# A fused perceiver block on 8 cores: the experts' exponentials move into the scores' PSUM bank, and the next maximum moves ahead of the later gates

## The chip, the cores and the metric

The kernel runs on the 8 cores of one Trainium2 chip. Each core works on its own share of the tokens, and the metric is the device time in microseconds of the slowest core. The engines are called by the profile's short names: PE is the matrix engine (TensorE), DVE is VectorE, ACT is ScalarE, POOL is GpSimd, and SP issues most of the DMAs.

## What is computed

The reference is one perceiver block, three residual stages over x of shape (64, 32, 256):

```
x = x + cross_attention(layernorm(x), context)        # 16 heads, 257 keys
x = x + linear_attention(layernorm(x), projections)   # 16 heads, random features
x = x + mixture(layernorm(x))                         # 16 heads, 8 experts, then a feed-forward
```

The change lies in the mixture stage alone. Its attention is

```
gv, go = gate(x, Wsel_v), gate(x, Wsel_o)             # sigmoid, kept for the 2 best of 8 experts
v   = einsum('bsd,bhse,hedp->bhsp', x, gv, Wv)
att = softmax(einsum('bhsp,bhtp->bhst', rope(q), rope(k)) / sqrt(64))
o   = einsum('bhst,bhtp->bhsp', att, v)
out = einsum('bhsp,bhse,hepd->bsd', o, go, Wo)
```

The softmax is what the change touches: its row maximum, the scores with the maximum taken off, the exponentials, their row sum, the reciprocal of it, and the product.

## The kernel before, in words

`mixture_attention` (from L1354) runs on each core over its own two tiles of 128 tokens. The 16 heads are taken in quarters of four. A step u = 2q + t is one quarter q of heads on one tile t, so there are 8 steps, 0 to 7, and each has four heads, h = 0 to 3; n = 4u + h counts the heads. Every engine has its own program, an instruction stream in an order written out by hand (`step` for POOL, ACT, DVE and PE), and the streams meet only at semaphores. Nothing is planned at run time: what stands first in a stream runs first, and a waiting instruction holds up all that stands behind it on that engine.

For each head, PE projects the values of all experts (`project_v`, L1892) into one of two PSUM banks, DVE multiplies them by the gates and sums over experts (`gate_v`, L1758 and L1762), PE forms the attention's output (`sum_v`, L1902), ACT copies it (L1612), POOL multiplies it by the output gates (`gate_o`, L1545), PE turns that (`turn_o`, L1910), ACT rounds it (`round_o`, L1616), DVE takes the rest (`split_o`, L1766), and PE multiplies by the output weights (`project_out`, L1922), three heads behind the projection.

The softmax of a step works on a 128x128 block for four heads and four batches. `softmax_front(u)` on DVE has the row maximum (L1741) and the subtraction (L1743); both read the scores, columns 0 to 127 of the PSUM bank `mo_sbank`. `exps(u)` on ACT (L1603) reads `mo_shifted` and writes `mo_exped`, both in SBUF; it is ACT's first instruction of step u. `softmax_back(u)` on DVE has the sum (L1748), the reciprocal (L1750) and the product `mo_att` (L1752), whose operands `mo_exped` and `mo_inv_sum` are both in SBUF; it comes at h = 0 of step u. PE turns the result (`turn_att`, L1883) before the last quarter of `project_out` of h = 0, into columns 128 to 255 of the same bank. The queries and keys of the two tiles of the next quarter are projected in the odd steps (`project_qk`, L1852), rotated by DVE (`rope_products`, L1734) and POOL (`rotate`, L1539).

Weights are split into a rounded part (ACT) and the rest of it. `split_wo` (L1442) and `split_wv` (L1437) are that second half for a head's output and value weights, two SBUF inputs of 128x1024 each, done by POOL or by DVE according to the head: in the last head of steps 2, 4 and 6, for example, both engines have one `split_wo` each. `split_wqk` (L1453) is the same for the queries' and keys' weights, on POOL.

The gates of the first quarter are made before the steps. Those of the other three quarters are made piece by piece on DVE during steps 0 and 1 (`later_gates(n)`, called at every head of quarter 0): a reciprocal at n = 1, 2, 3, then maximum and comparison at n = 3, the choice of the best (L1706, L1708, L1710) at n = 4, of the second best at n = 5 and 6, and the two closing products (L1718, L1720) at n = 7.

DVE's own order within a head is that of L1772 to L1795: rotation products of the next step, `softmax_back` at h = 0, `gate_v`, `split_o`, then the later gates, `split_wo`, and at h = 3 `softmax_front` of the next step; `update_src` (L1770) and `split_wv` follow.

Of the kernel before, what the change touches and what calls it, by code (L numbers as in the profile page):

```python
# [14 lines left out]
P = 128  # L15
BATCH, SEQ, DIM = 64, 32, 256
# [8 lines left out]
BPT = P // SEQ  # L25
# [1328 lines left out]
def mixture_attention(nc, io, g):  # L1354
# [5 lines left out]
    with ExitStack() as ctx:  # L1360
        def sb(name, shape, dt=F32):
            return ctx.enter_context(nc.sbuf_tensor(name, shape, dt))

        def bank(name):
            return ctx.enter_context(nc.psum_tensor(name, [P, 512], F32))
# [11 lines left out]
        same, cross = sb("mo_same", [P, 2, 2 * P]), sb("mo_cross", [P, 2, 2 * P])  # L1377
        qk = sb("mo_qk", [P, 2, 2, 2, P])

        row_max, shifted, exped = sb("mo_row_max", [P, BPT]), sb("mo_shifted", [P, BPT, SEQ]), sb("mo_exped", [P, BPT, SEQ])  # L1380
        row_sum, inv_sum, att = sb("mo_row_sum", [P, BPT]), sb("mo_inv_sum", [P, BPT]), sb("mo_att", [P, BPT, SEQ])
        attT = sb("mo_attT", [P, QHEADS, SEQ])

# [51 lines left out]
        def split_wv(engine, ops, q, h):  # L1435
            engine.wait_ge(wv_rounded, QHEADS * q + h + 1)
            ops.tensor_tensor(wv_lo[:, h], wv_raw[:, h], wv_hi[:, h].bitcast(F32), ALU.subtract).then_inc(wv_split[h % 2], 1)  # L1437


        def split_wo(engine, ops, q, h):  # L1440
            engine.wait_ge(wo_rounded, QHEADS * q + h + 1)
            ops.tensor_tensor(wo_lo[:, h], wo_raw[:, h], wo_hi[:, h].bitcast(F32), ALU.subtract).then_inc(wo_split[h % 2], 1)  # L1442
# [37 lines left out]
        def split_ff_bias(dve, i):  # L1480

            k, at, parts, raw = ((0, 32, g.ff_b1_parts, g.ff_b1_raw), (0, 96, g.ff_b1_parts, g.ff_b1_raw), (1, 32, g.ff_b2_parts, g.ff_b2_raw))[i]
            row = slice(at, at + 1)
            dve.wait_ge(g.ff_biases_rounded, k + 1)
            nc.vector.tensor_tensor(parts[row, :], raw[row, :], parts[row, :].bitcast(F32), ALU.subtract).then_inc(g.ff_biases_split, 1)

        sbank, qkbank, obank = bank("mo_sbank"), bank("mo_qkbank"), bank("mo_obank")
        score, turned_att = sbank[:, 0:P], sbank[:, P:2 * P]
        vbank = [bank(f"mo_vbank{i}") for i in range(2)]
        turned_x = [sbank[:, DIM:], vbank[1][:, 0:DIM]]  # L1490
        gbank = bank("mo_gbank")
# [176 lines left out]
        def _(dve):  # L1668
# [58 lines left out]
            def rope_products(w, part):  # L1727
                if w + part > 0:
                    dve.wait_ge(qk_rotated, w + part)
                dve.wait_ge(qk_projected, w + part + 1)  # L1730
                pair = [P, 2, 2, P]
                both = qkbank[:, :].rearrange("p (s a t) -> p a s t", s=2, a=2)
                for to, rope in ((same, rope_same), (cross, rope_cross)):
                    ins = nc.vector.tensor_tensor(to[:, :, :].rearrange("p a (s t) -> p a s t", s=2), both,  # L1734
                                                  rope[:, :].rearrange("p (s t) -> p s t", s=2).unsqueeze(1).to_broadcast(pair), ALU.mult)
                ins.then_inc(qk_products, 1)

            def softmax_front(u):
                wide = [P, BPT, SEQ]
                dve.wait_ge(scores_ready, u + 1)  # L1740
                nc.vector.tensor_reduce(row_max[:, :], score.rearrange("p (b t) -> p b t", b=BPT), AX_X, ALU.max).then_inc(row_max_ready, 1)  # L1741
                dve.wait_ge(row_max_ready, u + 1)
                nc.vector.tensor_tensor(shifted[:, :, :], score.rearrange("p (b t) -> p b t", b=BPT), row_max[:, :].unsqueeze(2).to_broadcast(wide),  # L1743
                                        ALU.subtract).then_inc(shifted_ready, 1)

            def softmax_back(u):
                dve.wait_ge(exps_ready, u + 1)
                nc.vector.tensor_reduce(row_sum[:, :], exped[:, :, :], AX_X, ALU.add).then_inc(sum_ready, 1)  # L1748
                dve.wait_ge(sum_ready, u + 1)
                nc.vector.reciprocal(inv_sum[:, :], row_sum[:, :]).then_inc(inv_ready, 1)  # L1750
                dve.wait_ge(inv_ready, u + 1)
                nc.vector.tensor_tensor(att[:, :, :], exped[:, :, :], inv_sum[:, :].unsqueeze(2).to_broadcast([P, BPT, SEQ]), ALU.mult).then_inc(att_ready, 1)  # L1752

            def gate_v(u, h):
                n, q, t = QHEADS * u + h, u // OWN, u % OWN
                dve.wait_ge(gates_ready, 1 if q == 0 else 2)
                dve.wait_ge(v_projected, n + 1)
                nc.vector.tensor_tensor(gated_v[:, h % 2].rearrange("p (d e) -> p d e", e=EXPERTS),  # L1758
                                        vbank[h % 2][:, :].rearrange("p (d e) -> p d e", e=EXPERTS),
                                        gate[:, q, t, 0, h].unsqueeze(1).to_broadcast([P, MOE_DIM, EXPERTS]), ALU.mult).then_inc(v_gated, 1)  # L1760
                dve.wait_ge(v_gated, n + 1)
                nc.vector.tensor_reduce(v[:, h], gated_v[:, h % 2].rearrange("p (d e) -> p d e", e=EXPERTS), AX_X, ALU.add).then_inc(v_ready, 1)  # L1762

            def split_o(n, h):
                dve.wait_ge(o_rounded, n + 1)
                nc.vector.tensor_tensor(o_lo[:, h % 2], gbank[:, :], o_hi[:, h % 2].bitcast(F32), ALU.subtract).then_inc(o_split, 1)  # L1766

            def update_src(u, t, par):
                dve.wait_ge(out_done, QHEADS * (u + 1))
                nc.vector.tensor_tensor(g.src[:, t], outbank[par][:, 0:DIM], g.src[:, t], ALU.add).then_inc(src_updated, 1)  # L1770

            def step(q, t, slot, first, last, final):  # L1772
                u = OWN * q + t
                par = slot % 2
                for h in range(QHEADS):
                    n = QHEADS * u + h
                    if par == 1 and h in (1, 2) and not final:
                        rope_products(u + 1, h - 1)
                    if h == 0:
                        softmax_back(u)  # L1780
                    gate_v(u, h)
                    if not (first and h < 2):
                        split_o(n - 2, h)
                    if q == 0:
                        later_gates(n)
                    if t == 0 and not first and h % 2 == 1:
                        split_wo(dve, nc.vector, q, h)
                    if h == 3 and not last:
                        softmax_front(u + 1)
                    if last and h > 0:  # L1790
                        split_ff_bias(dve, h - 1)
                    if h == 3 and not first:
                        update_src(u - 1, (u - 1) % OWN, 1 - par)
                    if t == OWN - 1 and not final and h % 2 == 1:
                        split_wv(dve, nc.vector, q + 1, h)  # L1795

            def later_gates(n):

                if 0 < n < QUARTERS:
                    sigmoids(1, slice(n, n + 1))  # L1800
                if n == 3:
                    find_best(1, 2, sigmoid)
                if n == 4:
                    lowest_of_best(1, 4, first_best)
                if n == 5:
                    take_out_first(1)
                    find_best(1, 8, rest)
                if n == 6:
                    lowest_of_best(1, 10, second_best)
                if n == 7:  # L1810
                    keep_gates(1)
# [442 lines left out]
def build(nc, io, out):  # L2254

    with ExitStack() as ctx:
        def sb(name, shape, dt=F32):
            return ctx.enter_context(nc.sbuf_tensor(name, shape, dt))

        def sem(name):  # L2260
            return nc.alloc_semaphore(name)

        g = Shared(nc, sb, sem)
        ones_set = sem("ones_set")
        with nc.Block() as block:
            @block.vector
            def _(dve):
                nc.vector.memset(g.ones[:, :], 1.0).then_inc(ones_set, 1)
                dve.wait_ge(ones_set, 1)

        before = nc.snapshot_sems()
        perceive(nc, io, g)
        nc.clear_and_free_semaphores(nc.allocated_since(before))
        nc.all_engine_barrier()
        g.src = sb("src", [P, OWN, DIM])
        g.place_feed_forward(sb)
        mixture_attention(nc, io, g)
        feed_forward(nc, io, g, out)
# [84 lines left out]
```

## Time and profile before

| what | value |
| --- | --- |
| time, median of 3 runs | 677.05 us (675.19 to 677.67) |
| the profiled execution's own time | 674.98 us |
| its span, slowest core (core 3) | 673.1 us |
| spans of the 8 cores | 668.5 to 673.1 us |
| mean granted clock of PE, by core | 0.989 to 0.997 |
| share of the span busy: PE, DVE, ACT, POOL | 92%, 69%, 60%, 54% |
| mixture attention on core 3, about | 497 to 651 us |

The span runs from the first to the last instruction of one core; the execution's time is 1.9 us more than the longest span. A matrix instruction overlaps the next, so that a high busy share of PE does not mean that it is at its peak; an idle gap of PE, however, is a true gap. Times in the rows are microseconds from the start of the span of core 3 unless marked ns.

### The profile page before, as it was taken

The numbers are of one execution on the slowest core, as the hardware profiler recorded it, in microseconds if no ns is written. First come the engines' busy times: TensorE is split into PE (matmuls) and PEld (weight loads), VectorE is DVE, ScalarE is ACT, GpSimd is POOL, SyncE is SP. The second block draws the span as 40 slices with busy tenths as digits, with TensorE's granted clock in tenths as the row PEclk, the third lists the DMA queues.
The fourth block names the chain that finished last, engine by engine and source line by source line (L and its number), as shares of the span: only waits on it lengthen the run. The fifth ranks groups of instructions, "written<-read, shape, count | busy, mean of one in ns | idle before, by whom it ended". The sixth has DMA issues, their size and how long they took to land. (4 is left out here: it accounts for less than half of the span.)

```text
span 673.1 us, 23761 instructions; the slowest of 8 cores (668.5 to 673.1 us)
## 1 busy us (share of the span) xinstructions
PE 621.8 (92%) x9729; PEld 558.6 (83%) x9729; DVE 464.1 (69%) x1010; ACT 404.3 (60%) x902; POOL 362.6 (54%) x565
## 2 busy tenths in 40 slices
PE   3979999999999999999999999989787899999996
PEld 2878998989988989989899898977685778888776
DVE  2556766765766656567666675658769998888866
ACT  2667777677676676676767767654552343635451
POOL 5564663663655626447566474525208568686442
PEclk9989999999999999999999999999799899999999
DMA  6252132322322322221121212000047325242000
GB/s 180 47 128 69 45 96 63 82 71 80 85 58 77 94 55 59 50 67 45 51 61 52 61 42 59 13 12 2 2 147 262 109 80 191 90 161 94 2 1 17
DMA packets 42539, 49.85 MB, mean 74 GB/s; under 512 B 24184, under 2 KB 27964, under 8 KB 42432
## 3 DMA queue, kind: packets, MB, share of 16 engines
q1 hardware_dynamic: 42432, 48.33, 24.9%
q8 instruction: 79, 1.29, 0.8%
q14 instruction: 28, 0.23, 0.1%
HBM read 45.94 MB, written 0.33 MB: 69 GB/s over the span
## 5 line engine op out<-in xcount | busy, mean ns | idle before, releaser
L402 POOL TENSOR_TENSOR xa_ctx_lo<-xa_ctx_ring,xa_ctx_hi 128x516 fp32r<-128x516 f32 x64 | 82.4, 1288 | 97.6 <-ACT xa_ctx_hi L539 97.6
L565 ACT ACTIVATE xa_probs<-xa_score,xa_neg_max 128x257 f32<-128x257 f32 x256 | 103.2, 485 | 31.7 <-DVE xa_neg_max L736 31.7
L731 DVE SCALAR_TENSOR_TENSOR xa_kT_lo<-xa_kbank,xa_bk,xa_kT_hi 128x258 fp32r<-128x258 f32 x128 | 61.7, 483 | 52.2 <-ACT xa_kT_hi L552 48.6
L740 DVE COPY xa_probsT<-xa_ptrans 128x512 f32<-128x512 f32 x63 | 43.6, 692 | 73.0 <-PE xa_ptrans L1080 72.6
L1046 PE MATMUL xa_kbank<-xa_ctx_hi,xa_wk_hi 128*128 128x258 f32 x256 | 79.7, 311 | 8.0 <-issue 5.1
L552 ACT ACTIVATE xa_kT_hi<-xa_kbank,xa_bk 128x258 fp32r<-128x258 f32 x128 | 61.6, 484 | 40.7 <-PE xa_kbank L1046 40.1
L736 DVE TENSOR_REDUCE xa_neg_max<-xa_score 128x2 f32<-128x514 f32 x128 | 82.1, 683 | 0.2 <-PE xa_score L1072 0.2
L1080 PE MATMUL xa_ptrans<-ident,xa_probs 128*128 128x128 f32 x508 | 76.2, 272 | 2.3 <-ACT xa_probsT L569 1.6
L1059 PE MATMUL xa_vbank<-xa_wv_hi,xa_ctx_hi 128*128 128x256 f32 x256 | 77.2, 301 | 0.0
L1046 PE MATMUL xa_kbank<-xa_ctx_hi,xa_wk_lo 128*128 128x258 f32 x256 | 73.2, 286 | 0.0
L1046 PE MATMUL xa_kbank<-xa_ctx_lo,xa_wk_hi 128*128 128x258 f32 x256 | 73.0, 285 | 0.0
L1059 PE MATMUL xa_vbank<-xa_wv_hi,xa_ctx_lo 128*128 128x256 f32 x256 | 71.8, 281 | 0.0
L1059 PE MATMUL xa_vbank<-xa_wv_lo,xa_ctx_hi 128*128 128x256 f32 x256 | 71.7, 280 | 0.0
L558 ACT ACTIVATE xa_v<-xa_vbank 128x512 f32<-128x512 f32 x64 | 38.3, 598 | 43.2 <-PE xa_vbank L1059 43.2
L1080 PEld LDWEIGHTS xa_ptrans<-ident,xa_probs 128*128 128x128 f32 x508 | 58.6, 140 | 2.7 <-ACT xa_probsT L569 1.8
L1046 PEld LDWEIGHTS xa_kbank<-xa_ctx_hi,xa_wk_hi 128*128 128x128 f32 x256 | 49.2, 192 | 11.6 <-issue 10.1
L1545 POOL TENSOR_TENSOR mo_gated_o<-mo_o,mo_gate 128x512 f32<-128x512 f32 x32 | 36.6, 1144 | 33.0 <-ACT mo_o L1612 33.0
L1093 PEld LDWEIGHTS xa_vbank<-xa_v,xa_probsT 128*32 128x32 f32 x4096 | 41.3, 110 | 12.0 <-issue 7.9
L427 POOL TENSOR_TENSOR xa_last_part<-xa_v_last_rows,xa_probs 128x68 f32<-128x68 f32 x64 | 20.1, 314 | 57.3 <-issue 47.0
L1093 PE MATMUL xa_vbank<-xa_v,xa_probsT 128*32 128x17 f32 x4096 | 47.4, 186 | 2.4 <-issue 2.2
L1046 PEld LDWEIGHTS xa_kbank<-xa_ctx_lo,xa_wk_hi 128*128 128x128 f32 x256 | 49.6, 194 | 0.0
L1046 PEld LDWEIGHTS xa_kbank<-xa_ctx_hi,xa_wk_lo 128*128 128x128 f32 x256 | 49.3, 192 | 0.0
(373 smaller groups left out, 1811.8 us busy)
## 6 DMA issues: line engine op xcount, KB each, us to landing
xa_ctx_ring<-in_ctxT SPq DMA_DIRECT2D x64, 258.0 KB, 3.0
mo_wv_raw<-in_mo_wv SPq DMA_DIRECT2D x16, 512.0 KB, 4.3
mo_wo_raw<-in_mo_wo SPq DMA_DIRECT2D x16, 512.0 KB, 4.4
xa_o_rows<-xa_o_part SPq DMA_DIRECT2D x248, 8.0 KB, 1.7
xa_v_last_rows<-v_last_dram SPq DMA_DIRECT2D x64, 34.0 KB
mo_wqk_raw<-in_mo_wqk SPq DMA_DIRECT2D x4, 512.0 KB, 5.3
mo_wv_raw<-in_ff_w SPq DMA_DIRECT2D x4, 512.0 KB, 4.0
x<-in_x SPq DMA_DIRECT2D x14, 128.0 KB, 2.6
```

Source lines behind the costliest of these rows:

```text
L402: nc.gpsimd.tensor_tensor(ctx_lo[:, n % CTX_PARTS], ctx_ring[:, n % BPT], ctx_hi[:, n % CTX_PARTS].bitcast(F32), ALU.subtract).then_inc(ct ...
L552: nc.scalar.activation(kT_hi[:, n % 2, c], kbank[c][:, 0:KEY_COLS], ACT.Identity, bias=bk[:, c:c + 1]).then_inc(k_rounded[c], 1)
L558: nc.scalar.activation(v[:, n % 2, :, :, 0:HEAD_DIM], vbank[:, :].rearrange("p (c h d) -> p c h d", c=CH, h=HEADS), ACT.Copy).then_inc(v_c ...
L565: nc.scalar.activation(probs[:, n % 2, gr], score[:, gr, 0:KEYS], ACT.Exp, bias=neg_max[:, gr:gr + 1]).then_inc(probs_ready, 1)
L731: nc.vector.scalar_tensor_tensor(kT_lo[:, n % 2, c], kbank[c][:, 0:KEY_COLS], bk[:, c:c + 1], kT_hi[:, n % 2, c].bitcast(F32), ALU.add, AL ...
L736: nc.vector.tensor_reduce(neg_max[:, 2 * c:2 * c + 2], score[:, 2 * c:2 * c + 2, 0:KEYS], AX_X, ALU.max, negate=True).then_inc(max_ready, 1)
L740: nc.vector.tensor_copy(probsT[:, 1], ptrans[:, :]).then_inc(pT_copied[1], 1)
L1046: ins = nc.tensor.matmul(kbank[c][:, 0:KEY_COLS], w[:, d, feats], part[:, n % CTX_PARTS, d], start=(k == 0), stop=(k == 5))
L1059: ins = nc.tensor.matmul(vbank[:, c * DIM:(c + 1) * DIM], part[:, n % CTX_PARTS, d, keys], w[:, d], start=(k == 0), stop=(k == 5))
L1080: ins = nc.tensor.transpose(area[:, (2 * kc + gr) * P:(2 * kc + gr + 1) * P], probs[:, n % 2, 2 * c + gr, kc * P:(kc + 1) * P], g.ident[:, :])
L1093: ins = nc.tensor.matmul(heads_out[rows, gr], probsT[:, gr // 2, 2 * kc + gr % 2, rows], v[:, n % 2, kc, GROUP_HEADS * gr + j], start=(kc ...
L1545: nc.gpsimd.tensor_tensor(gated_o[:, h % 2].rearrange("p (e d) -> p e d", e=EXPERTS), o[:, h].unsqueeze(1).to_broadcast([P, EXPERTS, MOE_D ...
```

## The change

The tile `mo_exped` in SBUF is gone. The exponentials are written by ACT to columns 256 to 383 of the PSUM bank `mo_sbank`, and `softmax_back` reads them there, for the row sum and for the product. In DVE's order at h = 3, `softmax_front(u + 1)` stands ahead of `later_gates(n)` and of `split_wo`, in place of behind both. No instruction is added or taken away, and no semaphore changes.

```diff
--- before.py
+++ after.py
@@ -1377,7 +1377,7 @@
         same, cross = sb("mo_same", [P, 2, 2 * P]), sb("mo_cross", [P, 2, 2 * P])
         qk = sb("mo_qk", [P, 2, 2, 2, P])
 
-        row_max, shifted, exped = sb("mo_row_max", [P, BPT]), sb("mo_shifted", [P, BPT, SEQ]), sb("mo_exped", [P, BPT, SEQ])
+        row_max, shifted = sb("mo_row_max", [P, BPT]), sb("mo_shifted", [P, BPT, SEQ])
         row_sum, inv_sum, att = sb("mo_row_sum", [P, BPT]), sb("mo_inv_sum", [P, BPT]), sb("mo_att", [P, BPT, SEQ])
         attT = sb("mo_attT", [P, QHEADS, SEQ])
 
@@ -1486,6 +1486,7 @@
 
         sbank, qkbank, obank = bank("mo_sbank"), bank("mo_qkbank"), bank("mo_obank")
         score, turned_att = sbank[:, 0:P], sbank[:, P:2 * P]
+        exped = sbank[:, 2 * P:3 * P].rearrange("p (b t) -> p b t", b=BPT)
         vbank = [bank(f"mo_vbank{i}") for i in range(2)]
         turned_x = [sbank[:, DIM:], vbank[1][:, 0:DIM]]
         gbank = bank("mo_gbank")
@@ -1781,12 +1782,12 @@
                     gate_v(u, h)
                     if not (first and h < 2):
                         split_o(n - 2, h)
+                    if h == 3 and not last:
+                        softmax_front(u + 1)
                     if q == 0:
                         later_gates(n)
                     if t == 0 and not first and h % 2 == 1:
                         split_wo(dve, nc.vector, q, h)
-                    if h == 3 and not last:
-                        softmax_front(u + 1)
                     if last and h > 0:
                         split_ff_bias(dve, h - 1)
                     if h == 3 and not first:
```

## Rows read from the trace of the kernel before

**Rows 1.** Stretch, length, then busy of PE, PEld, DVE, ACT, POOL (count), clock, DMA

```profile
505.00:546.00 41.00, 33.77 (x437) 27.45 (x436) 38.90 (x62) 11.19 (x24) 26.98 (x21) 0.96 0.45 160
530.00:536.00 6.00, 4.15 (x18) 3.79 (x18) 5.90 (x10) 0.00 (x0) 1.59 (x3) 0.72 0.23 81
580.00:614.00 34.00, 34.00 (x403) 28.53 (x402) 29.46 (x47) 16.11 (x29) 25.77 (x17) 1.00 0.37 125
```

**Rows 2.** Waits of PE, 505 to 650 us (total, times, longest)

```profile
PE mo_sbank L1883 <- DVE mo_att L1752: 3.9, 4, 1.5
...
PE mo_qkbank L1852 <- DVE mo_cross L1734: 1.8, 1, 1.8
```

**Rows 3.** Instructions on the exponentials' tile (ns: lowest, median, highest)

```profile
L1752 DVE TENSOR_TENSOR mo_att<-mo_exped,mo_inv_sum x8: 291/790/1954, 508.7 to 631.4; 128x128 f32<-128x128 f32 x8
```

**Rows 4.** VectorE's instructions on the scores' bank, same view

```profile
L1741 DVE TENSOR_REDUCE mo_row_max<-mo_sbank x8: 276/280/292, 507.1 to 629.9; 128x4 f32<-128x128 f32 x8
L1743 DVE TENSOR_TENSOR mo_shifted<-mo_sbank,mo_row_max x8: 291/292/293, 507.5 to 630.2; 128x128 f32<-128x128 f32 x8
```

**Rows 5.** VectorE in order of time, steps 0 and 1 (start, duration)

```profile
519.67 1.29 DVE L1701 TENSOR_TENSOR mo_equal<-mo_sigmoid,mo_top 128x384 f32<-128x384 f32 x1
520.89 0.28 DVE L1741 TENSOR_REDUCE mo_row_max<-mo_sbank 128x4 f32<-128x128 f32 x1
...
521.87 0.29 DVE L1748 TENSOR_REDUCE mo_row_sum<-mo_exped 128x4 f32<-128x128 f32 x1 [0.38 <-ACT mo_exped L1603]
...
522.40 1.95 DVE L1752 TENSOR_TENSOR mo_att<-mo_exped,mo_inv_sum 128x128 f32<-128x128 f32 x1
...
526.19 2.77 DVE L1706 TENSOR_TENSOR mo_ranked<-mo_equal,mo_rank 128x384 f32<-128x384 f32 x1
...
530.51 0.68 DVE L1734 TENSOR_TENSOR mo_same<-mo_qkbank,mo_rope_same 128x512 f32<-128x512 f32 x1
```

**Rows 6.** GpSimd in order of time, same stretch

```profile
518.16 2.39 POOL L1453 TENSOR_TENSOR mo_wqk_lo<-mo_wqk_raw,mo_wqk_hi 128x1024 fp32r<-128x1024 f32 x1
520.51 1.35 POOL L1545 TENSOR_TENSOR mo_gated_o<-mo_o,mo_gate 128x512 f32<-128x512 f32 x1
521.83 2.38 POOL L1442 TENSOR_TENSOR mo_wo_lo<-mo_wo_raw,mo_wo_hi 128x1024 fp32r<-128x1024 f32 x1
...
526.16 2.38 POOL L1437 TENSOR_TENSOR mo_wv_lo<-mo_wv_raw,mo_wv_hi 128x1024 fp32r<-128x1024 f32 x1
...
531.86 1.42 POOL L1539 TENSOR_TENSOR mo_qk<-mo_same,mo_cross 128x256 f32<-128x256 f32 x2 [1.69 <-DVE mo_cross L1734]
```

**Rows 7.** VectorE in order of time, end of step 1

```profile
544.70 0.28 DVE L1741 TENSOR_REDUCE mo_row_max<-mo_sbank 128x4 f32<-128x128 f32 x1
...
545.55 1.22 DVE L1437 TENSOR_TENSOR mo_wv_lo<-mo_wv_raw,mo_wv_hi 128x1024 fp32r<-128x1024 f32 x1
```

**Rows 8.** GpSimd in order of time, end of step 1

```profile
546.79 1.04 POOL L1545 TENSOR_TENSOR mo_gated_o<-mo_o,mo_gate 128x512 f32<-128x512 f32 x1 [4.09 <-ACT mo_o L1612]
```

**Rows 9.** TensorE in order of time: the attention's turns of steps 1, 2, 3, 7

```profile
524.41 0.33 PE L1883 MATMUL mo_sbank<-ident,mo_att 128*128 128x128 f32 x1 [0.77 <-DVE mo_att L1752]
...
548.03 0.33 PE L1883 MATMUL mo_sbank<-ident,mo_att 128*128 128x128 f32 x1 [1.49 <-DVE mo_att L1752]
...
563.63 0.27 PE L1883 MATMUL mo_sbank<-ident,mo_att 128*128 128x128 f32 x1
...
632.30 0.33 PE L1883 MATMUL mo_sbank<-ident,mo_att 128*128 128x128 f32 x1 [1.01 <-DVE mo_att L1752]
```

**Rows 10.** VectorE in order of time, last heads of steps 2 and 6

```profile
559.48 1.29 DVE L1442 TENSOR_TENSOR mo_wo_lo<-mo_wo_raw,mo_wo_hi 128x1024 fp32r<-128x1024 f32 x1
...
626.99 3.00 DVE L1442 TENSOR_TENSOR mo_wo_lo<-mo_wo_raw,mo_wo_hi 128x1024 fp32r<-128x1024 f32 x1
```

**Rows 11.** GpSimd in order of time, last heads of steps 2 and 6

```profile
559.65 3.38 POOL L1442 TENSOR_TENSOR mo_wo_lo<-mo_wo_raw,mo_wo_hi 128x1024 fp32r<-128x1024 f32 x1
...
626.50 2.41 POOL L1442 TENSOR_TENSOR mo_wo_lo<-mo_wo_raw,mo_wo_hi 128x1024 fp32r<-128x1024 f32 x1
```

## The prediction

> **What bounds the kernel now.** I read the busy time by stretch first. From 505 to 546 us, steps 0 and 1 of the mixture, DVE is busy 38.90 of 41 us and PE only 33.77; from 580 to 614 us PE is busy all 34.00 and DVE 29.46 [rows 1]. So DVE bounds the first quarter, where the later gates are made, and PE bounds the rest. Next the waits of PE: in 145 us it stands still for 3.9 us before the turn of the attention, in four places, and once for 1.8 us before the keys' projection, both times for DVE [rows 2]. The four places are steps 0, 1, 2 and 7; the last three waits are 0.77, 1.49 and 1.01 us, and in step 3 (563.63) as in steps 4 to 6 there is none [rows 9]. These and what DVE loses in steps 0 and 1 are all that the change can win.
>
> Why is the product late? Its eight executions take 291 to 1954 ns, median 790, for 128 columns [rows 3]. The subtraction of the same size, whose big input is in PSUM, takes 291 to 293 ns in all eight [rows 4]. The time line tells what the slow ones do: the product of step 1 starts at 522.40 and ends at 524.35, just after GpSimd's split of 521.83, which ends at 524.21 [rows 5, 6]. At 526.19 a comparison of 384 columns does the same against the split of 526.16: it ends at 528.96, 0.42 us after the split's end at 528.54. A DVE instruction with two SBUF inputs waits for the POOL instruction that runs, then goes next. Step 6 shows it with equal partners: DVE's split is reached at 626.99, POOL's runs from 626.50 to 628.91, and DVE's ends at 629.99, 1.08 us later [rows 10, 11]. The order of arrival decides.
>
> **Part 1, the PSUM operand.** The sum moves from an SBUF to a PSUM source. Nearest rows: the maximum of 520.89, from PSUM, takes 0.28 us and the sum of 521.87, from SBUF, 0.29 [rows 5]; I take nothing, ends 0 and 0.03 us. The product takes the subtraction's 292 ns in place of its own and no longer waits for POOL. ACT's exponential now writes PSUM; no row has ACT writing there. I take no change; a tenth of a microsecond either way is the bound, since in steps 2, 4 and 6 a DVE split stands between `softmax_front` and `softmax_back` and covers it. The Trainium skill's page "VectorE: DVE Perf Modes", section "The TRN2 errata", has a rule that speaks against this part: a VectorE instruction with a PSUM source pays 120 cycles of fixed cost against 58 from SBUF. By it sum and product together would be 0.13 us longer in each step, an estimate from that page. The rows of the maximum and the sum, equal within 0.01 us, speak against the rule here, and I go by them.
>
> **Part 2, steps 0 and 1.** At the end of step 0 the scores are ready before DVE gets there. So `softmax_front(1)`, 0.52 us, now runs ahead of the gates' reciprocal. The comparison at 519.67 takes 1.29 us only because POOL's split holds it until 520.55 (518.16 + 2.39), so it ends at 520.96 as before [rows 5, 6]. The exponentials are then long done; the sum starts at 520.89 in place of 521.87, and the product at 521.42, ending at 521.71 in place of 524.35: 2.64 us earlier. PE's 0.77 us wait goes.
>
> The comparison of 526.19 is reached 2.4 us earlier (the rounded output of head 2, which hangs on POOL's product of 520.51 + 1.35 and does not move, costs 0.3 of it), about 523.8. It meets POOL's split of 521.83, waits to 524.21 and ends 0.42 later at 524.63, in place of 528.96: 4.3 us earlier. After the next two gate instructions the rotation products start near 525.9 in place of 530.51, 4.6 us earlier. PE's 1.8 us wait for them goes, and with it the reason for the low granted clock of 0.72 in 530 to 536 us [rows 1, 2].
>
> Not all of it lasts. Between there and the second pair of rotation products, POOL's `gate_o` and its two rotations of 0.7 us each [rows 6] now fall on DVE's next SBUF pairs, two gate instructions and a value-weight split: I put 0.4 us for the rounding that DVE then outruns, 0.3 for `gate_o`, 0.6 for a rotation, 1.3 in all, an estimate by laying the streams against each other. That leaves 3.3 us. Bounds: 4.6 if none collides, 2.2 if one whole POOL split of 2.4 us does. From there to the turn in step 2 both engines keep their distance, and the product there, 0.77 us before (PE's wait for it ended at 548.03), saves 0.48 more. Gain at that turn: 3.3 + 0.5 = 3.8 us. PE still waits there, by about 1 us.
>
> **Part 3, steps 2, 4 and 6.** Here `softmax_front` passes DVE's `split_wo`. In step 2 that split is reached at 559.48, just before POOL's of 559.65. It ends at 560.77, and POOL's, 2.38 us of work, shows 3.38 because it waits [rows 10, 11]. After the change DVE arrives at 560.00. POOL's split begins at 559.65 and, at the 2.41 us of its like in step 6, holds the inputs until 562.06; DVE's ends 1.08 later, at 563.14, in place of 560.77. Behind it stand `update_src` (0.33: 0.85 from 544.70 to 545.55 less the 0.52 of `softmax_front`) [rows 7], sum and reciprocal (0.53 from 521.87 to 522.40) [rows 5] and the product's 0.29; less the 0.07 by which rows overlap, it ends at 564.22, and PE wants it at 563.63 [rows 9]. New wait: 0.64 us, and 0.05 for the restart. Step 4 repeats the pattern. That is 2 x 0.69 = 1.4 us lost. Bounds: nothing, if DVE's split still comes first, and 1.7 each if POOL's takes the 3.38 us that its row shows.
>
> In step 6 POOL is first already. DVE's split ends at 629.99 with or without the change, but `softmax_front` no longer stands behind it, so the product ends near 631.08. PE was free at 631.29 and waited 1.01 us [rows 9]. That wait and its restart go: 1.06 us won.
>
> The weights that these splits make are used a step later, and SP reloads the raw tile only after POOL's own split, so neither PE nor a DMA becomes late. In the odd steps the order ahead of `split_wv` changes only in step 1. What is late next is PE's own work.
>
> **The sum.** 3.8 - 1.4 + 1.1 = 3.5 us. The profiled execution takes 674.98 us, its span 673.1; it would take 671.5. It was faster than the median of the three runs, 677.05, by 2.1 us, which is spread. From the median: 673.6 us.
>
> **Rivals.**
> *POOL wins one more race (chance 0.2).* In step 1, keeping the gates (two products) now stands between `softmax_front` and `split_wv`. Before, that split came 0.85 us after the maximum's start and `gate_o` 2.09 after it (544.70, 545.55, 546.79) [rows 7, 8]. With 1.06 us of gates in between, DVE arrives at 1.91, 0.18 us ahead of POOL. If POOL comes first, DVE loses about 1 us and PE's wait in step 2 grows by it: gain 2.5, 674.6 us. For it: the margin is thin. Against: DVE is ahead by the rows.
> *No reversal in steps 2 and 4 (0.15).* DVE gets its split in first, or PE does not reach the turn early. Then 1.4 us are kept: gain 4.9, 672.2 us. Against: the arrival misses POOL's by 0.3 us.
> *The product still waits for POOL (0.08),* since its second operand stays in SBUF. Part 1 does nothing then; most of part 2 comes from the order alone, but 0.3 us return in step 1, 0.5 in step 2 and 0.1 in steps 3 and 5: gain about 2.5, 674.5 us. Against: the subtraction has the same operands and never waits.
> *Slower: the granted clock falls in the new waits (0.06).* Places: PE's waits ahead of the turns of steps 2, 3 and 5. Price: the stretch of 6 us at 0.72 cost 1.7 us of PE work (0.28 x 6). The point from which it decides is the third such fall: 5.1 - 3.5 = 1.6 us slower, 678.6 us. Against: the waits of 1.49 and 1.01 us are not in a stretch of low clock on the page; the fall comes only where PE had waited several times within 10 us.
>
> **How the numbers follow.** The forecast has 0.51. About 0.5%, 3.4 us, is what a measurement of this kernel can tell from no change, and the forecast of 3.5 sits on that line. Half of its cases and the no-reversal rival give faster, with a little of the others by spread: 0.46. The other half, the lost race and the waiting product give 0.48 within it, and the clock and spread 0.06 slower. The range takes the no-reversal case with half a microsecond of spread at one end, and the lost race with 1.5 us at the other: 671.5 to 676.0.
>
> **What would show it.** Right: eight products of 0.29 us; no wait of PE for the rotation products; the start of step 2's turn, counted from the end of POOL's split of 518.16, 3.8 us earlier than the 27.5 of before; POOL's splits in steps 2 and 4 at 2.4 us and DVE's at 3 us, where before they had 3.4 and 1.3; PE's wait at the turn 0.6 us in steps 3 and 5 and none in step 7. Wrong: products that still vary; DVE's split in the last head of step 2 at 1.3 us; a new low-clock stretch; or step 2's turn earlier by under 2.5 us.

## The result, and the profile after

The changed kernel takes 671.64 us, the median of 4 runs (671.27 to 672.9), against 676.91 for the kernel before: ratio 0.9934, 95% interval 0.9916 to 0.9952. The forecast was 673.6 us in a range from 671.5 to 676.0, so the measured time lies inside it by 0.14 us only. A repeat with more executions, below, gives 673.77 us and 0.9970 (0.9948 to 0.9991). In the last two experiments several cores show a granted clock of 0.94 to 0.95 in most executions, of the kernel before too, so their run times are not used, and rows are of cores at 0.985 or more.

The traces allow a sharper measure than the times, since the cores reach the mixture's first turn 3.8 to 6.3 us apart in every profiled execution. I take the time from the start of step 0's attention turn (L1883 before, L1884 after) to the start of the last addition to `src` on each core, and the median of the eight cores; below it is called the stage. It is 141.08 us before and 138.37 after: 2.7 us shorter, where 3.5 were forecast. What lies ahead of it (505.6 and 506.0 us) and behind it (23.1 in both) did not change.

| from turn to turn, us | 0 to 1 | 1 to 2 | 2 to 3 | 3 to 4 | 4 to 5 | 5 to 6 | 6 to 7 | 7 to the end |
| --- | --- | --- | --- | --- | --- | --- | --- | --- |
| before | 15.41 | 23.70 | 15.60 | 18.23 | 15.52 | 18.24 | 16.68 | 17.69 |
| after | 14.49 | 21.71 | 16.16 | 18.28 | 16.16 | 18.32 | 15.51 | 17.68 |

(Each entry is a median of its own over the cores, so a row does not add up to the stage exactly.) So 2.9 us come from steps 0 to 2, 1.2 are lost in steps 2 and 4, and 1.2 come from step 6. All rows below are of core 3, as before. First the instructions on the scores' bank, the counterpart of [rows 3, 4] (lowest, median, highest in ns):

```profile
L1744 DVE TENSOR_TENSOR mo_shifted<-mo_sbank,mo_row_max x8: 291/292/293, 506.1 to 624.8; 128x128 f32<-128x128 f32 x8
L1604 ACT ACTIVATE mo_sbank<-mo_shifted x8: 281/282/282, 506.4 to 626.3; 128x128 f32<-128x128 f32 x8
L1749 DVE TENSOR_REDUCE mo_row_sum<-mo_sbank x8: 273/280/292, 506.7 to 627.8; 128x4 f32<-128x128 f32 x8
L1753 DVE TENSOR_TENSOR mo_att<-mo_sbank,mo_inv_sum x8: 291/291/292, 507.3 to 628.3; 128x128 f32<-128x128 f32 x8
```

All eight products take 291 or 292 ns now, the subtraction's time. The sum from PSUM has 280 ns as its median, and ACT's exponential, which now writes PSUM, 282, where before it had 312 (311 to 313). Next DVE in order of time in steps 0 and 1, against [rows 5]:

```profile
518.86 1.02 DVE L1702 TENSOR_TENSOR mo_equal<-mo_sigmoid,mo_top 128x384 f32<-128x384 f32 x1
...
520.33 0.29 DVE L1753 TENSOR_TENSOR mo_att<-mo_sbank,mo_inv_sum 128x128 f32<-128x128 f32 x1
...
522.77 0.79 DVE L1707 TENSOR_TENSOR mo_ranked<-mo_equal,mo_rank 128x384 f32<-128x384 f32 x1
...
524.80 0.68 DVE L1735 TENSOR_TENSOR mo_same<-mo_qkbank,mo_rope_same 128x512 f32<-128x512 f32 x1
...
528.11 2.45 DVE L1715 SCALAR_TENSOR_TENSOR mo_rest<-mo_first_best,mo_sigmoid 128x384 f32<-128x384 f32 x1
...
532.79 0.68 DVE L1735 TENSOR_TENSOR mo_same<-mo_qkbank,mo_rope_same 128x512 f32<-128x512 f32 x1
```

and POOL in the same stretch, against [rows 6]:

```profile
517.06 2.40 POOL L1453 TENSOR_TENSOR mo_wqk_lo<-mo_wqk_raw,mo_wqk_hi 128x1024 fp32r<-128x1024 f32 x1
519.41 1.37 POOL L1546 TENSOR_TENSOR mo_gated_o<-mo_o,mo_gate 128x512 f32<-128x512 f32 x1
520.75 2.40 POOL L1442 TENSOR_TENSOR mo_wo_lo<-mo_wo_raw,mo_wo_hi 128x1024 fp32r<-128x1024 f32 x1
...
524.41 0.52 POOL L1567 MEMSET ff_b_raw<- 128x512 f32 x1
524.87 0.52 POOL L1567 MEMSET x<- 64x512 f32 x1
525.37 2.38 POOL L1437 TENSOR_TENSOR mo_wv_lo<-mo_wv_raw,mo_wv_hi 128x1024 fp32r<-128x1024 f32 x1
527.71 1.03 POOL L1546 TENSOR_TENSOR mo_gated_o<-mo_o,mo_gate 128x512 f32<-128x512 f32 x1
528.72 1.42 POOL L1540 TENSOR_TENSOR mo_qk<-mo_same,mo_cross 128x256 f32<-128x256 f32 x2
```

The product of step 1 (520.33 to 520.62) runs while POOL's `gate_o` of 519.41 does, and does not wait for it. The product of 522.77 (with the ranks; the prediction calls it a comparison) meets the split of 520.75 and ends 0.41 us behind it, as forecast. But the instruction of 528.11, the rest of the sigmoid after the best expert is taken out, takes 2.45 us where 0.55 would do. It comes while `gate_o` of 527.71 runs, and waits not for that alone but for both halves of the rotation too: POOL is done at 530.14, and 0.42 later it ends.

PE's turns and waits, against [rows 9]; the last line is step 2's turn on core 4:

```profile
522.40 0.27 PE L1884 MATMUL mo_sbank<-ident,mo_att 128*128 128x128 f32 x1
...
535.45 0.31 PE L1903 MATMUL mo_obank<-mo_v,mo_attT 32*32 32x64 f32 x8 [1.07 <-DVE mo_v L1763]
536.62 0.55 PE L1911 MATMUL mo_gbank<-ident,mo_gated_o 128*128 128x128 f32 x3 [0.86 <-POOL mo_gated_o L1546]
...
544.18 0.27 PE L1884 MATMUL mo_sbank<-ident,mo_att 128*128 128x128 f32 x1
...
560.34 0.33 PE L1884 MATMUL mo_sbank<-ident,mo_att 128*128 128x128 f32 x1 [0.48 <-DVE mo_att L1753]
...
628.65 0.30 PE L1884 MATMUL mo_sbank<-ident,mo_att 128*128 128x128 f32 x1
...
540.47 0.33 PE L1884 MATMUL mo_sbank<-ident,mo_att 128*128 128x128 f32 x1 [1.21 <-DVE mo_att L1753]
```

On core 3 the waits at the turns of steps 1 and 2 are gone, and there is none for the rotation products. In their place PE waits 1.07 us for the gated values and 0.86 for `gate_o` in step 1. The first of the two is due to the 2.45 us: in the kernels below that take these away it does not occur, while the second stays at 0.7. The missing wait at step 2's turn is not DVE's gain but PE's loss: on seven cores PE ran part of step 1 at a low granted clock and came to the turn late. On core 4, whose clock was 1.00 throughout the mixture, PE waits 1.21 us there after the same two waits in step 1 (so do cores 1 and 5 in the repeat), and the turn comes 36.1 us after step 0's. On the others it is 36.1 to 36.6, but for core 5, which was held up in step 0. The turn of step 3 waits 0.48 us, new; that of step 7 does not wait. The reversal of the splits in DVE's rows of steps 2 and 6, against [rows 10]:

```profile
556.08 3.14 DVE L1442 TENSOR_TENSOR mo_wo_lo<-mo_wo_raw,mo_wo_hi 128x1024 fp32r<-128x1024 f32 x1
...
560.00 0.29 DVE L1753 TENSOR_TENSOR mo_att<-mo_sbank,mo_inv_sum 128x128 f32<-128x128 f32 x1
...
625.03 2.47 DVE L1442 TENSOR_TENSOR mo_wo_lo<-mo_wo_raw,mo_wo_hi 128x1024 fp32r<-128x1024 f32 x1
```

and POOL's in step 2, against [rows 11]:

```profile
555.73 2.40 POOL L1442 TENSOR_TENSOR mo_wo_lo<-mo_wo_raw,mo_wo_hi 128x1024 fp32r<-128x1024 f32 x1
```

In step 2 POOL's split comes first and takes 2.40 us (3.38 before), DVE's 3.14 (1.29 before), and the product starts at 560.00, just too late for PE. Last the stretches, columns as in [rows 1]:

```profile
536.00:546.00 10.00, 9.38 (x117) 8.07 (x117) 9.64 (x18) 4.16 (x9) 4.82 (x4) 0.83 0.01 2
...
580.00:614.00 34.00, 33.52 (x393) 28.04 (x392) 30.32 (x44) 15.54 (x30) 24.28 (x18) 1.00 0.38 125
```

PE is no longer busy for all of 580 to 614 us: 0.48 us are the new wait of step 5. And the low granted clock did not go, it moved: the 6 us at 0.72 from 530 are now 10 us at 0.83 from 536, right behind the two waits of step 1. The two cost PE the same 1.7 us of work (0.28 x 6 and 0.17 x 10), but the turn of step 2 came hardly later for it, as core 4 shows.

### The profile page after: what moved, and what is told of

It is laid out like the page before. It is cut to its first block and busy times, and to the rows that moved or that the text cites. A ratio compares the mean times of both kernels' runs of the same rounds, so it can differ in the third digit from the quotient of the medians.

```text
span 671.0 us, 23761 instructions; the slowest of 8 cores (665.7 to 671.0 us)
## 1 busy us (share of the span) xinstructions
PE 621.7 (93%) x9729; PEld 558.7 (83%) x9729; DVE 462.1 (69%) x1010; ACT 404.1 (60%) x902; POOL 360.8 (54%) x565
## 3 DMA queue, kind: packets, MB, share of 16 engines
q8 instruction: 79, 1.29, 0.8%
```

## The experiments

Every stage is the cores' median as above; two more kernels, whose times are not used, stand at the end.

| kernel | stage, us | ratio to before (95%) |
| --- | --- | --- |
| before | 141.08 | 1 |
| changed | 138.37 | 0.9934 (0.9916 to 0.9952) |
| changed, repeated | 138.44 | 0.9970 (0.9948 to 0.9991) |
| operand alone | 139.37 | 0.9968 (0.9950 to 0.9986) |
| order alone | 139.26 | 0.9972 (0.9954 to 0.9990) |
| changed, steps 2 and 4 as before | 136.99 | 0.9955 (0.9934 to 0.9976) |
| changed, rest of the sigmoid earlier | 137.31 | 0.9937 (0.9912 to 0.9962) |
| both of these | 135.68 | 0.9923 (0.9904 to 0.9942) |
| changed, memsets in step 3 | 137.14 | 0.9956 (0.9937 to 0.9975) |

**The changed kernel again.**

> The changed kernel once more. From the turn of step 0's attention to the last addition to src the cores' median was 141.1 us before and 138.4 after, 2.7 us, but the medians of the two kernels' times lay 5.3 us apart. Theory A (only the mixture stage became shorter, the rest is spread of the few executions): ratio 0.996 (0.994 to 0.998), the stage again 138.4 us. Theory B (something ahead of or behind that stage became faster too): ratio 0.992 to 0.994, and a start of the stage 2 to 3 us earlier than before in the cores' median.

Stage 138.44 us, its start at 505.6: theory A. 2.7 of 676 us are a ratio of 0.996, which lies in this interval, from 10 executions, and just outside that of the first measurement, from 4. I take the first ratio's surplus as spread; nothing in the traces accounts for it.

**The operand alone.** The order of before; of the diff only the two hunks that move the exponentials to PSUM:

```diff
-        row_max, shifted, exped = sb("mo_row_max", [P, BPT]), sb("mo_shifted", [P, BPT, SEQ]), sb("mo_exped", [P, BPT, SEQ])
+        row_max, shifted = sb("mo_row_max", [P, BPT]), sb("mo_shifted", [P, BPT, SEQ])
...
+        exped = sbank[:, 2 * P:3 * P].rearrange("p (b t) -> p b t", b=BPT)
```

> Only the exponentials in PSUM, the order as before. Theory A (in step 1 it is the product's wait for POOL that makes DVE late, and the later collisions only depend on when DVE comes free): the comparison of head 4 comes after POOL's weight split of step 0 instead of during the next one, DVE's rest-of-sigmoid again waits out POOL's rotation, so step 2's turn is 2.9 us earlier as in the changed kernel; steps 3 and 5 lose nothing; step 7's wait falls from 1.0 to 0.5 us. Stage 137.7 us, shorter than the changed kernel's 138.4, ratio to before 0.995. Theory C (the order is what wins, the operand saves only the product's own excess where PE waits for it): 0.8 + 0.5 + 0.5 us, stage 139.4 us, ratio 0.9975.

Stage 139.37: theory A falls, C's number holds, by 0.9, 0.3 and 0.5 us for its 0.8, 0.5 and 0.5. The turn of step 1 is 0.9 us earlier, step 2's only 1.2, since in step 1 another wait took back what was won. DVE (core 2), the choice of the best expert:

```profile
522.98 3.66 DVE L1711 TENSOR_TENSOR mo_first_best<-mo_ranked,mo_top 128x384 f32<-128x384 f32 x1
```

and POOL around it:

```profile
522.35 0.52 POOL L1567 MEMSET x<- 64x512 f32 x1
522.84 2.38 POOL L1437 TENSOR_TENSOR mo_wv_lo<-mo_wv_raw,mo_wv_hi 128x1024 fp32r<-128x1024 f32 x1
525.19 1.03 POOL L1546 TENSOR_TENSOR mo_gated_o<-mo_o,mo_gate 128x512 f32<-128x512 f32 x1
```

It reaches POOL's split 0.14 us after its start, and waits for the split and for `gate_o` behind it, until POOL stands idle at 526.22: 3.66 us. Here too DVE did not get in at the next boundary.

**The order alone.** The diff's third hunk only.

> Only the order, the exponentials in SBUF. Theory A: in step 1 the product comes 1 us earlier and waits for POOL's short product only, about 0.3 us; step 2's turn is 2.4 us earlier; steps 3 and 5 lose 0.6 to 0.8 us each, step 7 gains 1.1. Stage 138.9 us, ratio 0.997. Theory C: stage within 0.2 us of the changed kernel's 138.4 less the operand's share, so 139.2 us or more only if the product again waits out a whole split (duration near 2 us in step 1).

Stage 139.26. The product of step 1 takes 0.6 us: theory A, 0.4 us short of the gain that it named. The stage alone would have fitted C too (139.2 or more), but its condition, a product near 2 us, did not occur. Steps 2 and 4 lose 0.8 each, as A said. Operand and order win 1.7 and 1.8 us alone, but 2.7 together: each by itself brings step 1's turn the same 0.9 us forward (14.49 and 14.50 us after step 0's), and that is counted once.

**Steps 2 and 4 as before.**

```diff
-                    if h == 3 and not last:
+                    if h == 3 and not last and u not in (2, 4):
                         softmax_front(u + 1)
...
                         split_wo(dve, nc.vector, q, h)
+                    if h == 3 and u in (2, 4):
+                        softmax_front(u + 1)
```

> The changed kernel, but in steps 2 and 4 the next step's maximum again stands behind DVE's weight split. Theory A (there the maximum in front lets POOL's split go first, and PE waits 0.48 us at the turns of steps 3 and 5): both waits gone, DVE's splits there back at 1.3 us and POOL's at 3.4, stage 137.2 us, ratio to before 0.9945. Theory D (the longer steps 2 and 4 have another cause, such as the PSUM bank): stage stays 138.4.

Theory A, with 1.4 us: stage 136.99, the intervals from turn 2 to 3 and 4 to 5 back at 15.54 and 15.52. DVE's split in step 2 (core 3):

```profile
553.38 1.27 DVE L1442 TENSOR_TENSOR mo_wo_lo<-mo_wo_raw,mo_wo_hi 128x1024 fp32r<-128x1024 f32 x1
```

and POOL's:

```profile
553.52 3.38 POOL L1442 TENSOR_TENSOR mo_wo_lo<-mo_wo_raw,mo_wo_hi 128x1024 fp32r<-128x1024 f32 x1
```

Here DVE comes 0.14 us ahead of POOL, where above it came 0.35 behind, and the loser shows its wait: 1.27 and 3.38, against 3.14 and 2.40.

**The rest of the sigmoid earlier.**

```diff
                 if n == 4:
                     lowest_of_best(1, 4, first_best)
+                    take_out_first(1)
                 if n == 5:
-                    take_out_first(1)
                     find_best(1, 8, rest)
```

> The changed kernel with the rest-of-sigmoid (L1715) one head earlier, at n = 4. In the changed kernel it takes 2.44 us at n = 5, because it waits out POOL's product and both halves of its rotation. At n = 4 POOL only fills memory (two memsets), so it should take 0.55 us. The comparison after the maximum then meets the rotation. Theory E (a DVE instruction gets in at the next POOL boundary, and the 2.44 us were particular to that instruction): comparison 0.9 to 1.1 us, step 2's turn 1.2 to 1.9 us earlier, stage 136.6 to 137.2 us. Theory F (POOL keeps the inputs through that product and both halves, whatever waits): comparison 1.8 to 1.9 us, step 2's turn 1.1 us earlier, stage 137.3 us.

Neither was right whole. DVE (core 3), the comparison and the split behind it:

```profile
528.57 0.79 DVE L1702 TENSOR_TENSOR mo_equal<-mo_rest,mo_top 128x384 f32<-128x384 f32 x1
529.28 1.76 DVE L1437 TENSOR_TENSOR mo_wv_lo<-mo_wv_raw,mo_wv_hi 128x1024 fp32r<-128x1024 f32 x1
```

and POOL's rotation, both halves in one line:

```profile
528.21 1.75 POOL L1540 TENSOR_TENSOR mo_qk<-mo_same,mo_cross 128x256 f32<-128x256 f32 x2
```

The rest takes 0.56 us at n = 4, and the comparison, which meets the first half of the rotation, gets in between the halves, 0.79 us; but the value-weight split behind it then waits for the second half (1.76 us). So DVE does get in at a boundary here, and the gain is F's all the same: step 2's turn 1.1 us earlier, stage 137.31.

**Both together.** The two edits above in one kernel.

> The earlier rest-of-sigmoid together with the order of before in steps 2 and 4. The two lie in different steps, so the gains should add: 1.4 us (steps 3 and 5, measured as stage 137.0) and 1.1 to 1.9 us (step 2's turn): stage 135.4 to 135.9 us, ratio to before 0.992 to 0.993. If the later steps do not pass the gain on, stage 137.0.

Stage 135.68, the sum of both within 0.3 us, 5.4 less than before. Its time, 670.75 us beside 675.86 of the kernel before on the same chip, is the lowest ratio of all, though its interval overlaps with others; the stage tells them apart.

**The memsets later.** In both places where DVE was passed over, POOL had run its two memsets (instructions that only fill a tile with zeros) shortly ahead. So I moved them from step 1 to step 3.

```diff
-                    if q == 0 and t == 1 and h == 0:
+                    if q == 1 and t == 1 and h == 0:
                         for raw in (g.ff_b1_raw, g.ff_b2_raw):
                             ins = nc.gpsimd.memset(raw, 0.0)
```

> The changed kernel with POOL's two memsets (L1567) moved from step 1 to step 3. In step 1, both times that a DVE instruction with two SBUF inputs waited out more than one POOL instruction, the memsets had run shortly before on POOL; in all other places DVE got in at the next boundary. Theory G (the memsets alter who is next): the rest-of-sigmoid at n = 5 waits out one POOL instruction at most, duration under 1.4 us, and step 2's turn is 1 us or more earlier, stage 137.4 us or less. Theory H (they do not): it still waits for both halves of the rotation, 1.8 us or more, less only what POOL is earlier; stage 137.8 to 138.4.

Theory G, with a stage of 137.14. DVE (core 1), the rest of the sigmoid:

```profile
525.38 1.12 DVE L1715 SCALAR_TENSOR_TENSOR mo_rest<-mo_first_best,mo_sigmoid 128x384 f32<-128x384 f32 x1
```

and POOL:

```profile
524.36 1.03 POOL L1546 TENSOR_TENSOR mo_gated_o<-mo_o,mo_gate 128x512 f32<-128x512 f32 x1
525.36 1.74 POOL L1540 TENSOR_TENSOR mo_qk<-mo_same,mo_cross 128x256 f32<-128x256 f32 x2
```

It waits for one half of the rotation and goes in before the other, which shows 1.74 for the pair in place of 1.42. The second pair of rotation products now starts 12.0 us after POOL's split of the queries' and keys' weights (13.3 in the changed kernel), and step 2's turn comes 4.1 us earlier than before. But the streams had also shifted by a microsecond, so this alone did not settle it. The same kernel shows what ends the effect. In step 3, where the memsets now stand (556.28 and 556.75 on core 1), the first DVE instruction with two SBUF inputs behind them is a value-weight split:

```profile
562.20 1.77 DVE L1437 TENSOR_TENSOR mo_wv_lo<-mo_wv_raw,mo_wv_hi 128x1024 fp32r<-128x1024 f32 x1
```

and POOL ahead of it:

```profile
561.14 1.04 POOL L1546 TENSOR_TENSOR mo_gated_o<-mo_o,mo_gate 128x512 f32<-128x512 f32 x1 [1.50 <-ACT mo_o L1613]
562.15 2.42 POOL L1540 TENSOR_TENSOR mo_qk<-mo_same,mo_cross 128x256 f32<-128x256 f32 x2
```

DVE is not passed over: it goes in between the halves of the rotation, on all eight cores. POOL had stood idle for 1.50 us between the memsets and this meeting.

**The memsets in step 2,** just ahead of another collision: the same lines, under `q == 1 and t == 0 and h == 1` and ahead of `gate_o`.

> The changed kernel with POOL's two memsets at head 1 of step 2, ahead of gate_o, just before DVE reaches its weight split there. In the changed kernel that split meets one POOL split and takes 3.2 us, and gate_o behind it shows 2.0 because DVE goes in between. Theory G (the first DVE request with two SBUF inputs after a memset is passed over until POOL stands idle): DVE's split waits out gate_o, POOL's split and the next gate_o and takes 4.5 us or more, and that gate_o shows 1.0. Theory H (memsets do not matter): DVE's split gets in at the next POOL boundary, 1.2 to 2.2 us if it comes during gate_o, 3.2 if during POOL's split. In step 1, without memsets, the rest-of-sigmoid takes 1.2 us as in the run with late memsets, stage 137.1 us under H; up to 1.5 us more under G.

DVE's weight split (core 5), which takes 1.2 us alone and 3.2 in the changed kernel:

```profile
543.43 6.99 DVE L1442 TENSOR_TENSOR mo_wo_lo<-mo_wo_raw,mo_wo_hi 128x1024 fp32r<-128x1024 f32 x1
```

and POOL:

```profile
541.66 0.52 POOL L1559 MEMSET ff_b_raw<- 128x512 f32 x1
542.12 0.52 POOL L1559 MEMSET x<- 64x512 f32 x1
542.61 1.03 POOL L1546 TENSOR_TENSOR mo_gated_o<-mo_o,mo_gate 128x512 f32<-128x512 f32 x1
543.61 2.38 POOL L1442 TENSOR_TENSOR mo_wo_lo<-mo_wo_raw,mo_wo_hi 128x1024 fp32r<-128x1024 f32 x1
545.96 1.03 POOL L1546 TENSOR_TENSOR mo_gated_o<-mo_o,mo_gate 128x512 f32<-128x512 f32 x1
546.96 2.38 POOL L1453 TENSOR_TENSOR mo_wqk_lo<-mo_wqk_raw,mo_wqk_hi 128x1024 fp32r<-128x1024 f32 x1
552.48 1.04 POOL L1546 TENSOR_TENSOR mo_gated_o<-mo_o,mo_gate 128x512 f32<-128x512 f32 x1 [3.14 <-ACT mo_o L1613]
```

Theory G, beyond its number: DVE lets four POOL instructions pass, each following the last without a gap, and works from 549.34, when POOL stands idle, to 550.42. Cores 2 to 7 show the same, 6.98 or 6.99 us. The interval from turn 2 to 3 grows from 16.16 to 21.63 us, and the stage on these cores to 142.3 to 143.2, beyond the 1.5 us that G allowed. Not all of it is DVE's wait: PE, which stood still for 3.2 us, has a granted clock of 0.51 from 552 to 559 us. The next meeting, in the last head of the step, is ordinary again (1.55 us). On cores 0 and 1, which ran this step at a lower clock, POOL stood idle for 0.4 us behind its first split, and DVE went in there: 3.20 us.

**A split moved behind the softmax.** `split_wv(1, 3)` from the end of step 1 to behind `split_o` in head 0 of step 2, on top of the kernel with both.

> The kernel with both improvements (stage 135.7), and DVE's value-weight split of the last head of step 1 moved behind softmax_back, gate_v and split_o of head 0 of step 2. PE waits 1.3 us there for the product, which stands behind that split (1.13 us). Theory A (the wait is DVE's own order, nothing else): wait 0.2 us, step 2's turn 1.1 us earlier, stage 134.6 us, ratio to before 0.990 to 0.992. Rival (DVE is full there and the split is only paid later): the turn is earlier but the step from it to step 3's turn is longer by as much, stage 135.5 us or more.

On cores 0 and 4, at a clock of 0.999, the stage is 135.25 and 135.27 us. The wait at step 2's turn falls from 1.3 to 0.2 us, and that turn comes 1.15 us earlier. The split then meets POOL's twice, 2.03 us long, and the interval to step 3's turn is 16.26 us in place of 15.59. Most of the 1.1 us is paid back; the rival is nearer, 0.4 us remain.

## Why the prediction was right, and where it missed

**The operand (part 1)** was right in mechanism and size: eight products of 0.29 us, no wait for POOL. ACT's write, which I took as unchanged, is 0.03 us shorter. The Trainium skill's page "ScalarE: Activation LUTs", section "Step-by-step: what each stage is for", says that ScalarE writes PSUM faster than SBUF, and the trace agrees: 282 against 312 ns. The fixed cost for PSUM sources, from the Trainium skill's page "VectorE: DVE Perf Modes", section "The TRN2 errata", does not show: the sum takes 280 ns from PSUM, where SBUF gave 286, and the product's 291 are also its shortest time from SBUF.

**Steps 0 and 1 (part 2)** gave 2.9 us (2.8 by the count that the prediction named), not 3.8. Up to the rotation products the sequence held: in both traces count from the end of POOL's split of the queries' and keys' weights (520.55 and 519.46). The products start at 9.96 us before and 5.34 after, 4.6 us earlier as forecast. The step that failed is the next: "1.3 in all", for the collisions up to the second pair. That pair starts at 15.85 before and 13.33 after, 2.5 us earlier and not 3.3; the term was 2.1 us. It was mis-sized by the rule behind it, that a DVE instruction waits for the POOL instruction that runs and "then goes next". It holds in the other meetings of the mixture, and fails for the first request behind POOL's memsets while POOL runs on without a gap, which the experiments show with 2.45, 3.66 and 6.99 us. With the rest of the sigmoid out of its way, or the memsets away from step 1, the second pair starts at 12.0, 3.8 us earlier: 0.8 of the 2.1 us are then left, within the 1.3, and the other 1.3 go with this one wait. The prediction's own example, the instruction of 526.19, was such a first request, but the trace of before could not tell: there POOL stood idle for 0.58 us after the split of 526.16, for want of ACT's copy. From the second pair to the turn 0.2 us came, where 0.48 were put in.

That PE still waits at step 2's turn "by about 1 us" was right where the clock stayed full (1.21 us on core 4); on the other cores the low clock took its place. That the low clock would go was wrong: it came back in step 1 behind the new waits, which the prediction had named as a sign of being wrong. In the kernels with the earlier rest, with both edits and with late memsets it does not occur in step 1, and PE waits 1.3 us at the turn. The rival that POOL wins the race for step 1's value-weight split did not occur: that split takes 1.22 us. On core 4 DVE is 0.17 us ahead (538.46 against 538.63), as the 0.18 of the prediction, and on core 3, at the low clock, 1.02.

**Steps 2 and 4 (part 3)** went as forecast, somewhat cheaper: 0.56 and 0.64 us in place of 0.69 each, with a wait of 0.48 in place of 0.64. (The prediction's rows give 564.22 - 563.63 = 0.59 for that wait; it does not say where its other 0.05 come from.) **Step 6** gave 1.17 in place of 1.06. Taking the order back in steps 2 and 4 won 1.4 us, so the reversal is shown as their cause. The Trainium skill's page "SBUF — State Buffer", section "SBUF: two separate sides", says that of a VectorE instruction with two SBUF inputs and a GpSimd one that reads SBUF, the one that starts first holds the port pair that they share for its whole length; the two splits agree, 1.29 and 3.38 us in one order, 3.14 and 2.40 in the other.

Of the rivals, the lost race and the waiting product (2.5 us each) are nearest to the measured 2.7, but neither mechanism occurred. The clock did fall after new waits, though only in step 1, where DVE set the pace; in steps 3 and 5, with waits of 0.48, it stayed at full speed. That the first time, 671.64 us, lies in the range owes something to luck: the stage was 0.8 us longer than forecast and the time 2.0 us shorter, by 2.6 us of spread that no trace accounts for. The repeat's 673.77 lies beside the forecast.

## What to carry to other kernels

An instruction that shares something with another engine should be moved with both time lines side by side. What counts is which of two starts first: DVE 0.14 us ahead gave 1.3 and 3.4 us, DVE 0.35 behind 3.1 and 2.4. A PSUM operand took an elementwise instruction out of that contest, on every core (0.29 us in all 64 executions of a profile), at no cost here. And an early start is worth only what the next meeting leaves of it: measure an interval inside the stage, since a gain of 0.4% hides in the spread of whole runs.

## What the runs showed of the hardware beyond that

The first DVE instruction with two SBUF inputs that comes after a GpSimd memset, while POOL has run without a gap since, is not let in between POOL's instructions but waits until POOL stands idle. In three places (the changed kernel's step 1, the same step with the operand alone, and step 2 with the memsets moved there) it waited out 2 to 4 POOL instructions and took 2.45 to 6.99 us; in the kernel before, POOL idled by itself after the one. Without a memset ahead, with another DVE instruction of two SBUF inputs in between, as in the kernel with the earlier rest, or with POOL idle in between, as in step 3 with late memsets, DVE got in at the next boundary, between the two halves of a rotation too. In the mixture of all eleven traces no other DVE instruction with two SBUF inputs waited out more than one POOL instruction. Why it is so, and whether the memset's size or kind matters, stays open.

One core or another is held up in step 0 when its weights land late. In the kernel with late memsets, core 5 waited 5.7 us on ACT for the DMA of the next keys' weights, and PE 4.3 us behind it. The same DMA came late (ACT waited 1.4 to 2.8 us for it) on the other cores whose stage is 1 to 2 us above the median in the traces, which is why the median of the cores is used.
